# Causal mask by a matmul, a plain maximum, and both norms' scaling on ScalarE, in a transformer layer on one core

## The chip, the cores and the metric

The kernel runs on one core of one Trainium2 chip. The metric is the device time of one execution in microseconds (us). The engines are TensorE (PE, its weight loads PEld), VectorE (DVE), ScalarE (ACT), GpSimd (POOL) and SyncE (SP), which here issues the loads and stores. Each works through its own queue in order and waits for the others on semaphores.

## The reference

One pre-norm transformer layer on x of 8 batches x 512 tokens x 256 channels, float32:

```
x = x + attention(layernorm(x))        # 16 heads of 16, rotary positions, causal mask, softmax
x = x + ffn(layernorm(x))              # silu(x Wg) * (x Wu), hidden 768, then Wd; int weights * 1/127
layernorm(x) = (x - mean) / sqrt(var + 1e-5)    # over the 256 channels, no gain, no offset
```

## The kernel before

A batch (512 tokens) is the unit of work, and the stages of several batches overlap in one software pipeline. One **turn** of the loop is 1152 slots. Each engine runs `turn(b)`, walks the slots and issues the steps whose number in its own table (`MAX_PE`, `MAX_DVE`, `PE_AT`, `ACT_AT`, ...) falls on the slot. So the tables are an order of work written out by hand, one for each engine; they hold no times. Tables named `..._START` order the first batch. In a steady turn TensorE does the scores of one batch, the exponentials' scores and values of another, and the projections and the feed-forward part of others.

**Scores for the row maximum.** Softmax subtracts a row maximum, which is computed by its own pass over q k^T. Float32 scores are made of bf16 products stacked along the contraction (96 rows). `scores_max` writes one PSUM bank of 512 columns, one **unit**: ten units for each group of four heads, 40 to a batch, 320 in all. A unit is one matmul of 512 columns (v = 0, 2), one of 384 and one of 128 (v = 1, 3), or two of 256 (v = 4); columns above the diagonal blocks are not computed. Two banks (`smax`) take turns. `row_max` on VectorE then reads a bank with one custom instruction for each piece, which adds the mask `hide` (0 or -1e30) from SBUF and takes the maximum, and writes the sums back into the bank; a second instruction reads the accumulator. Its end frees the bank: TensorE's next unit for it waits (`s_out`). `split_max`, `turn_max` and `copy_max` turn the maxima into two bf16 rows, which SP copies under the q rows of `q_stack`.

**Exponentials.** `scores_exp` recomputes the scores, transposed, with 98 rows (the two extra rows subtract the maximum), into two banks `sexp`; ScalarE takes exp into `prob`; GpSimd zeroes the masked part (`keep`); `prob_values` multiplies by the values.

**The norms.** `norm_stats` (VectorE) takes mean and variance of four 256-channel pieces, GpSimd's `root` raises var + eps to -0.5 (one instruction on 128x4 numbers), and `norm_apply` (VectorE) does (x - mean) * root in four instructions of 128x256, in SBUF. The first norm (`xt`) is done well ahead, in the batch before's turn; the second (`x2n`, from `res`) lies between `attn_out` (wo) and the feed-forward part: TensorE turns `x2n` with eight 128-column transposes (`x2_turned`), and gate and up follow from it.

## Time and profile before

| | us |
|---|---|
| median of 3 runs | 682.13 (676.73 to 689.88) |
| the profiled execution, its own time | 679.59 |
| its span, first to last instruction | 677.9 |
| TensorE busy | 560.9 (83%) |
| VectorE busy | 499.8 (74%) |
| ScalarE busy | 338.3 (50%) |
| GpSimd busy | 342.5 (51%) |

"Busy" counts the time in which an engine has at least one instruction in flight. A matmul's record is longer than its turn on the array (its tail overlaps the next one), so how long a matmul keeps the next waiting is read from start to start. The granted clock is 1.00 when TensorE has its upper level (2.4 GHz) in the whole of a stretch and falls towards 0.5 where it has the lower one (1.2 GHz). The loop is steady from about 115 us to 549 us; before it the pipeline fills, after it it drains.

### The profile page before, as it was taken

How to read it: one execution, taken by the hardware profiler on the slowest of the kernel's cores; microseconds unless marked ns; L12 is line 12 of the kernel's file. 1: busy time of each engine (PE TensorE's matmuls, PEld its weight loads, DVE VectorE, ACT ScalarE, POOL GpSimd, SP SyncE). 2: the span in 40 equal slices, each digit the busy share in tenths (PEclk: the TensorE clock that was granted, in tenths of full speed). 3: DMA queues.
4: the chain of work that ended last, by engine and by line, in shares of the span. 5: the costliest groups of instructions: out<-in, count | busy, mean ns of one | idle time of the engine just before them, and what ended most of it. 6: DMA issues, size and time to landing. Idle time of an engine off the chain costs nothing.

```text
span 677.9 us, 11511 instructions
## 1 busy us (share of the span) xinstructions
PE 560.9 (83%) x3842; PEld 356.5 (53%) x3842; DVE 499.8 (74%) x1631; ACT 338.3 (50%) x597; POOL 342.5 (51%) x460
## 2 busy tenths in 40 slices
PE   0633876898999899999989898989998999898575
PEld 0420433364655566466647565656655664565354
DVE  5486686889868996799688977898689857961331
ACT  2212342655557455546745655645574665656241
POOL 4363157427833685257733783269426762343122
PEclk9995697899999998998999899989999999999978
DMA  7045214432162334323353227313541245001001
GB/s 263 31 140 179 78 57 147 134 111 94 49 199 68 109 94 141 110 83 109 99 151 110 93 56 211 97 61 95 170 127 49 93 142 152 5 2 50 15 0 34
DMA packets 54830, 67.90 MB, mean 100 GB/s; under 512 B 3312, under 2 KB 45552, under 8 KB 54768
## 3 DMA queue, kind: packets, MB, share of 16 engines
q1 hardware_dynamic: 52608, 63.19, 30.5%
q10 hardware_dynamic: 2160, 3.93, 1.6%
q8 instruction: 33, 0.54, 0.3%
q14 instruction: 29, 0.24, 0.1%
HBM read 37.49 MB, written 29.36 MB: 99 GB/s over the span
## 4 chain that ended last, share of the span: by engine, by line
PE 53%; DVE 34%; issue 3%; ACT 3%; DMA 3%; POOL 2%; SPq 1%; POOLq 0%; DVEq 0%; ACTq 0%
PE work L651 22%; DVE smax L513 11%; PE pvo L743 8%; PE front L651 8%; PE smax L682 7%; PE sexp L719 4%; DVE x2n L497 3%; DVE xt L497 3%; DVE rope L617 2%; DVE rope L614 2%; DVE st L485 2%; DVE row_max L513 2%; ACT prob L407 2%; DMA k_stack<-parts 1%; PE work L664 1%
## 5 line engine op out<-in xcount | busy, mean ns | idle before, releaser
L513 DVE CUSTOM_DVE_ANT_0 smax<-smax,hide 128x512 f32<-128x512 f32 (+3 forms) x512 | 237.7, 515 | 60.9 <-PE smax L682 60.7
L407 ACT ACTIVATE prob<-sexp 128x512 f32<-128x512 f32 x320 | 177.6, 600 | 136.9 <-PE sexp L719 90.5
L322 POOL TENSOR_SCALAR_AFFINE_SELECT prob<-prob 128x256 f32<-128x256 f32 x256 | 103.0, 410 | 213.4 <-ACT prob L407 209.8
L682 PE MATMUL smax<-k_stack,q_stack 96*128 96x512 bf16 (+3 forms) x512 | 123.8, 317 | 39.2 <-DVE row_max L513 29.5
L719 PE MATMUL sexp<-q_stack,k_stack 98*128 98x512 bf16 (+3 forms) x512 | 118.8, 308 | 9.1 <-ACT prob L407 7.4
L682 PEld LDWEIGHTS smax<-k_stack,q_stack 96*128 96x128 bf16 x512 | 40.3, 100 | 89.0 <-DVE row_max L513 54.6
L743 PE MATMUL pvo<-prob,vaug 128*32 128x512 f32 (+3 forms) x1024 | 77.4, 444 | 1.3 <-ACT prob L407 1.3
L360 POOL TENSOR_TENSOR h_lo<-sil,h_hi 128x512 fp32r<-128x512 f32 x48 | 61.4, 1286 | 31.5 <-ACT h_hi L418 31.3
L719 PEld LDWEIGHTS sexp<-q_stack,k_stack 98*128 98x128 bf16 x512 | 41.3, 99 | 57.9 <-ACT prob L407 28.3
L513 DVE DVE_READ_ACCUMULATOR2_ANT row_max<- 128x1 f32 x512 | 70.9, 139 | 0.0
L559 DVE SCALAR_TENSOR_TENSOR sil<-work,sil 128x512 f32<-128x512 f32 x48 | 33.0, 688 | 32.5 <-PE work L651 32.1
L743 PEld LDWEIGHTS pvo<-prob,vaug 128*32 128x32 f32 x1024 | 30.4, 111 | 48.9 <-issue 41.9
L651 PE MATMUL work<-wd_hi,h_hi 128*128 128x256 f32 x192 | 50.7, 300 | 3.1 <-POOL h_lo L360 3.1
L414 ACT ACTIVATE sil<-work 128x512 f32<-128x512 f32 x48 | 28.7, 599 | 48.8 <-PE work L651 48.7
L327 POOL TENSOR_TENSOR rope<-rope,sin_sb 128x512 f32<-128x512 f32 x32 | 40.9, 1280 | 18.0 <-DVE rope L617 17.3
L651 PE MATMUL work<-wd_hi,h_lo 128*128 128x256 f32 x192 | 49.3, 293 | 0.0
L355 POOL TENSOR_TENSOR part<-rope,part 128x512 bf16<-128x512 f32 x32 | 38.5, 1203 | 16.0 <-ACT part L453 16.0
L351 POOL TENSOR_TENSOR rope<-rope,part 128x512 f32<-128x512 f32 x32 | 37.1, 1158 | 15.0 <-ACT part L449 15.0
L651 PE MATMUL work<-x2T_hi,wg_hi 128*128 128x512 f32 x96 | 43.1, 449 | 1.8 <-DVE x2T_lo L503 1.8
L449 ACT ACTIVATE part<-rope 128x512 bf16<-128x512 f32 x32 | 20.2, 631 | 47.7 <-POOL rope L330 47.7
L330 POOL TENSOR_TENSOR rope<-rope 128x512 f32<-128x512 f32 x32 | 41.0, 1282 | 2.5
L651 PE MATMUL work<-x2T_hi,wu_hi 128*128 128x512 f32 x96 | 41.4, 431 | 0.9 <-DVE sil L559 0.8
(98 smaller groups left out, 1067.5 us busy)
## 6 DMA issues: line engine op xcount, KB each, us to landing
parts<-part SPq DMA_DIRECT2D x32, 384.0 KB, 2.4
q_stack<-parts SPq DMA_DIRECT2D x32, 384.0 KB, 4.4
k_stack<-parts SPq DMA_DIRECT2D x32, 384.0 KB, 5.2
parts<-part SPq DMA_DIRECT2D x32, 256.0 KB, 2.5
xt<-x SPq DMA_DIRECT2D x8, 512.0 KB, 3.6
parts<-part SPq DMA_DIRECT2D x32, 128.0 KB, 2.4
res<-x SPq DMA_DIRECT2D x8, 512.0 KB, 3.5
out<-res SPq DMA_DIRECT2D x8, 512.0 KB, 3.4
```

The costliest lines, as they stand in the source:

```text
L322: pool.affine_select(out=v, in_=v, compare_op=ALU.is_ge, fill=0.0, base=0, pattern=[[0, 2], [1, P]], channel_multiplier=-1).then_inc(E["ma ...
L327: pool.tensor_tensor(rope[:, t % 2, 1, :], rope[:, t % 2, 1, :], sin_sb[:, :], ALU.mult)\
L330: pool.tensor_tensor(rope[:, t % 2, 0, :], rope[:, t % 2, 0, :], rope[:, t % 2, 1, :], ALU.add)\
L355: pool.tensor_tensor(part[:, t % 2, (2, 0)[t % 2], :], rope[:, t % 2, 0, :], part[:, t % 2, 1, :], ALU.subtract).then_inc(E["qk_low"], 1)
L360: pool.tensor_tensor(h_lo[:, n, :], sil[:, n % SIL_SLOTS, :], h_hi[:, n, :], ALU.subtract)\
L407: act.activation(prob[:, u, :], sexp[:, k % EXP_BANKS, :], ACT.Exp, scale=DK ** -0.5)\
L497: last = dve.tensor_scalar(dst[:, i, :], src[:, i, :], mv[:, i, 0:1], rs[:, 1, i:i + 1], ALU.subtract, ALU.mult)
L513: return dve.tensor_tensor_reduce(out=keys, in0=keys, in1=hide[:, S - n:S], scale=1.0, scalar=BELOW_ALL, op0=ALU.add, op1=ALU.max, accum_o ...
L651: last = pe.matmul(dst, w(k), m(k), start=k == n == 0, stop=k == k_tiles - 1 and n == len(products) - 1)
L682: return pe.matmul(bank[:, at:at + P * (i + 1)], qs[0:STACK, h, P * i:P * (i + 1)], ks[0:STACK, h, 0:P * (i + 1)], start=True, stop=True)
L719: return pe.matmul(bank[:, at:at + S - P * j], ks[0:rows, h, P * j:P * (j + 1)], qs[0:rows, h, P * j:S], start=True, stop=True)
L743: last = pe.matmul(pvo[32 * c:32 * (c + 1), P * j:S], vaug[:, j, G * g + c, :], p, start=j == 0, stop=j == TT - 1)
```

## The change

1. **Mask on TensorE.** `hide` becomes two equal 128x128 triangles in bf16. Ahead of each unit's scores TensorE multiplies the bf16 identity by `hide` into the diagonal blocks of the bank (`start=True`), 128 columns for v = 0 and 2, 256 columns otherwise, and the scores are accumulated on top (`start=False`). The mask matmul takes over the wait for a free bank. TensorE's fill now waits for `hide`; VectorE's no longer does.
2. **Plain maximum.** VectorE reads a bank with `tensor_reduce`: one instruction for 512 columns, two for 384 and 128, and a single one with two results for the two halves of 256. Nothing is written back into the bank and no accumulator is read.
3. **Scaling on ScalarE.** `norm_stats` also writes -mean (one more 128x4 instruction), GpSimd multiplies it by the root (one more 128x4 instruction behind the first, which waits for it), and ScalarE does root * x + (-mean * root) as an activation with per-partition scale and bias, four of 128x256 for each norm. Its queue now has them between exponentials.
4. **Other tables.** Every order table holds other numbers.

```diff
--- before.py
+++ after.py
@@ -43,42 +43,43 @@
...
-MAX_PE = (434, 453, 515, 516, 551, 569, 579, 633, 659, 679, 704, 727, 736, 773, 786, 795, 837, 842, 865, 875, 877,
...
+MAX_PE = (509, 518, 537, 548, 595, 599, 615, 656, 681, 684, 708, 709, 713, 730, 744, 795, 820, 845, 863, 871, 880,
...
         st2, mv2 = sb("st2", [P, TT, 6], F32), sb("mv2", [P, TT, 2], F32)
-        rs1, rs2 = sb("rs1", [P, 2, TT], F32), sb("rs2", [P, 2, TT], F32)
+        rs1, rs2 = sb("rs1", [P, 3, TT], F32), sb("rs2", [P, 3, TT], F32)
         minus_half = sb("minus_half", [P, TT], F32)
...
         ident, identb = sb("ident", [P, P], F32), sb("identb", [P, P], BF16)
-        hide = sb("hide", [P, S], BF16)
+        hide = sb("hide", [P, 2, P], BF16)
         x2n = sb("x2n", [P, TT, D], F32)
...
         def _(pool):
             pool.memset(ident[:, :], 0.0).then_inc(E["iden"], 1)
-            pool.memset(hide[:, :], 0.0).then_inc(E["hidden"], 1)
+            pool.memset(hide[:, :, :], 0.0).then_inc(E["hidden"], 1)
             pool.memset(ones_col[:, :], 1.0).then_inc(E["ones_col"], 1)
...
             pool.wait_ge(E["hidden"], 1)
-            pool.affine_select(out=hide[:, S - P:S], in_=hide[:, S - P:S], compare_op=ALU.is_ge,
-                               fill=BELOW_ALL, base=0, pattern=[[-1, P]],
+            pool.affine_select(out=hide[:, :, :], in_=hide[:, :, :], compare_op=ALU.is_ge,
+                               fill=BELOW_ALL, base=0, pattern=[[0, 2], [-1, P]],
                                channel_multiplier=1).then_inc(E["hidden"], 1)
...
             def root(b, shift, rs, var, done):
...
                 pool.tensor_tensor(rs[:, 1, :], rs[:, 0, :], minus_half[:, :], ALU.pow).then_inc(done, 1)
+                wait_for(pool, done, 2, b, shift, 1)
+                pool.tensor_tensor(rs[:, 2, :], rs[:, 2, :], rs[:, 1, :], ALU.mult).then_inc(done, 1)
...
                             half = ks[STACK:STACK + MAXROWS, 0:H // 2, :]
-                            pool.wait_ge(E["root1"], 1)
+                            pool.wait_ge(E["root1"], 2)
                             pool.memset(half, -1.0).then_inc(E["ones_low"], 1)
...
+            def norm_apply(b, shift, dst, src, rs, which):
+
+                wait_for(act, E["root" + which], 2, b, shift, 2)
+                for i in range(TT):
+                    last = act.activation(dst[:, i, :], src[:, i, :], ACT.Identity, bias=rs[:, 2, i:i + 1],
+                                          scale=rs[:, 1, i:i + 1])
+                last.then_inc(E["norm" + which], 1)
+
             def values(b, d, i):
...
                         high(b, d, E["aT_full"], E["aT_high"], aT_hi, k, wk[:, k, :])
+                    for d, _ in due(ACT_AT["apply1"], q, b, ACT_START["apply1"]):
+                        norm_apply(b, d, xt, xt, rs1, "1")
                     for d, k in due(ACT_AT["x1T"], q, b, ACT_START["x1T"]):
                         high(b, d, E["x1T_full"], E["x1T_high"], x1T_hi, k, wf[:, :])
+                    for d, _ in due(ACT_AT["apply2"], q, b):
+                        norm_apply(b, d, x2n, res, rs2, "2")
                     for d, k in due(ACT_AT["x2T"], q, b):
...
                 wait_for(dve, E["aggr" + which], 2 * TT, b, shift, 2 * TT)
+                dve.tensor_scalar(rs[:, 2, :], mv[:, :, 0], -1.0, None, ALU.mult)
                 dve.tensor_scalar(rs[:, 0, :], mv[:, :, 1], EPS, None, ALU.add).then_inc(E["var" + which], 1)
-
-            def norm_apply(b, shift, dst, src, mv, rs, which):
-                wait_for(dve, E["root" + which], 1, b, shift, 1)
-                for i in range(TT):
-                    last = dve.tensor_scalar(dst[:, i, :], src[:, i, :], mv[:, i, 0:1], rs[:, 1, i:i + 1],
-                                             ALU.subtract, ALU.mult)
-                last.then_inc(E["norm" + which], 1)
...
             def row_max(b, d, g, u):
                 use, r, v = max_use(g, u), u // 5, u % 5
+                bank = smax[:, use % MAX_BANKS, :]
                 wait_for(dve, E["s_full"], S_USES, b, d, use + 1)
-
-                def most(i, j, at):
-
-                    n = P * (i + 1)
-                    keys = smax[:, use % MAX_BANKS, at:at + n]
-                    return dve.tensor_tensor_reduce(
-                        out=keys, in0=keys, in1=hide[:, S - n:S], scale=1.0,
-                        scalar=BELOW_ALL, op0=ALU.add, op1=ALU.max, accum_out=nm[:, g, i, j:j + 1])
-
                 if v == 4:
-                    most(1, 2 * r, 0)
-                    last = most(1, 2 * r + 1, 2 * P)
-                elif v % 2 == 0:
-                    last = most(3, 2 * r + v // 2, 0)
-                else:
-                    most(2, 2 * r + v // 2, 0)
-                    last = most(0, 2 * r + v // 2, 3 * P)
+                    last = dve.tensor_reduce(nm[:, g, 1, 2 * r:2 * r + 2],
+                                             bank.rearrange("p (h c) -> p h c", h=2), AX.X, ALU.max)
+                else:
+                    h = 2 * r + v // 2
+                    if v % 2 == 0:
+                        last = dve.tensor_reduce(nm[:, g, 3, h:h + 1], bank, AX.X, ALU.max)
+                    else:
+                        dve.tensor_reduce(nm[:, g, 2, h:h + 1], bank[:, 0:3 * P], AX.X, ALU.max)
+                        last = dve.tensor_reduce(nm[:, g, 0, h:h + 1], bank[:, 3 * P:S], AX.X, ALU.max)
                 last.then_inc(E["s_out"], 1)
...
                         norm_stats(b, d, xt, st1, mv1, rs1, "1")
-                    for d, _ in due(DVE_AT["apply1"], q, b, DVE_START["apply1"]):
-                        norm_apply(b, d, xt, xt, mv1, rs1, "1")
                     for d, k in due(DVE_AT["aT"], q, b):
...
                         norm_stats(b, d, res, st2, mv2, rs2, "2")
-                    for d, _ in due(DVE_AT["apply2"], q, b):
-                        norm_apply(b, d, x2n, res, mv2, rs2, "2")
                     for d, t in due(DVE_AT["qk"], q, b, DVE_START["qk"]):
...
-            dve.wait_ge(E["hidden"], 2)
             fill(turn)
...
                 def score(h, i, at):
                     return pe.matmul(bank[:, at:at + P * (i + 1)], qs[0:STACK, h, P * i:P * (i + 1)],
-                                     ks[0:STACK, h, 0:P * (i + 1)], start=True, stop=True)
+                                     ks[0:STACK, h, 0:P * (i + 1)], start=False, stop=True,
+                                     skip_group_check=True)
...
                 if v == 4:
+                    diag = bank.rearrange("p (k c) -> p k c", c=P)[:, 1:4:2, :]
+                    pe.matmul(diag, identb[:, :], hide[:, :, :], start=True, stop=False, skip_group_check=True)
                     score(G * g + 2 * r, 1, 0)
...
                 elif v % 2 == 0:
+                    pe.matmul(bank[:, 3 * P:S], identb[:, :], hide[:, 0, :], start=True, stop=False,
+                              skip_group_check=True)
                     last = score(head, 3, 0)
                 else:
+                    pe.matmul(bank[:, 2 * P:S], identb[:, :], hide[:, :, :].rearrange("p k c -> p (k c)"),
+                              start=True, stop=False, skip_group_check=True)
                     score(head, 2, 0)
...
             pe.wait_ge(E["iden"], 3)
+            pe.wait_ge(E["hidden"], 2)
             pe.wait_ge(E["w_lo"], 1)
```

The three places where the order matters most. First TensorE, from `prob_values` of the third group to the transposes of the second norm (pvo is prob times values, `front` the projections, sexp and smax the two kinds of scores). Before:

```order
L719 MATMUL sexp<-q_stack,k_stack 128x512 [waits t_out,m_in1]
L682 MATMUL smax<-k_stack,q_stack 128x256 [waits s_out]
L682 MATMUL smax<-k_stack,q_stack 128x256
L719 MATMUL sexp<-q_stack,k_stack 128x384 [waits t_out]
L719 MATMUL sexp<-q_stack,k_stack 128x128
...
L719 MATMUL sexp<-q_stack,k_stack 128x512 [waits t_out]
L719 MATMUL sexp<-q_stack,k_stack 128x384 [waits t_out]
L719 MATMUL sexp<-q_stack,k_stack 128x128
L682 MATMUL smax<-k_stack,q_stack 128x512 [waits s_out,stack_in3]
L719 MATMUL sexp<-q_stack,k_stack 128x256 [waits t_out]
L719 MATMUL sexp<-q_stack,k_stack 128x256
L664 MATMUL work<-ident,x2n 128x128 [waits norm2]
```

Now:

```order
L694 MATMUL smax<-hide,identb 128x256 [waits s_out]
L680 MATMUL smax<-k_stack,q_stack 128x384
L680 MATMUL smax<-k_stack,q_stack 128x128
L686 MATMUL smax<-hide,identb 128x2x128 [waits s_out]
L680 MATMUL smax<-k_stack,q_stack 128x256 x2
L724 MATMUL sexp<-q_stack,k_stack 128x512 [waits t_out]
...
L690 MATMUL smax<-hide,identb 128x128 [waits s_out,stack_in3]
L680 MATMUL smax<-k_stack,q_stack 128x512
L694 MATMUL smax<-hide,identb 128x256 [waits s_out]
L680 MATMUL smax<-k_stack,q_stack 128x384
L680 MATMUL smax<-k_stack,q_stack 128x128
L662 MATMUL work<-ident,x2n 128x128 [waits norm2]
```

The line of dots stands for the projection matmuls. Between pvo and the x2n transposes there are now four units of smax, each with its mask matmul, where there were two without; the exponentials' scores ahead of the transposes are fewer by two units (two of the three that remain stand just ahead of the first row shown).

Second, ScalarE at the same place of the turn (sil is the silu of the feed-forward part, part the bf16 pieces of q and k). Before:

```order
L407 ACTIVATE prob<-sexp 128x512 [waits pv_full,t_full]
L407 ACTIVATE prob<-sexp 128x512 [waits t_full] x2
L423 ACTIVATE oT<-pvo 128x512 [waits o_turned,pv_full]
L407 ACTIVATE prob<-sexp 128x512 [waits t_full] x2
L449 ACTIVATE part<-rope 128x512 [waits parts_sent1,qk_rot]
L407 ACTIVATE prob<-sexp 128x512 [waits t_full] x2
L393 ACTIVATE x2T_hi<-work 128x512 [waits x2T_full]
L453 ACTIVATE part<-rope 128x512 [waits qk_rest]
L393 ACTIVATE x2T_hi<-work 128x512 [waits x2T_full]
L407 ACTIVATE prob<-sexp 128x512 [waits t_full] x3
```

Now:

```order
L434 ACTIVATE oT<-pvo 128x512 [waits o_turned,pv_full]
L418 ACTIVATE prob<-sexp 128x512 [waits pv_full,t_full]
L418 ACTIVATE prob<-sexp 128x512 [waits t_full]
L402 ACTIVATE x2n<-res,rs 128x256 [waits root2]
L402 ACTIVATE x2n<-res,rs 128x256 x3
L418 ACTIVATE prob<-sexp 128x512 [waits t_full]
L468 ACTIVATE part<-rope 128x512 [waits qk_rest]
L464 ACTIVATE part<-rope 128x512 [waits parts_sent1,qk_rot]
L396 ACTIVATE x2T_hi<-work 128x512 [waits x2T_full]
L418 ACTIVATE prob<-sexp 128x512 [waits t_full] x3
```

The four activations that write x2n stand behind the first two exponentials of the last head group, and the third exponential stands behind them.

Third, VectorE from the second norm's statistics to the end of its part of the norm. Before:

```order
L492 TENSOR_SCALAR rs<-mv 128x4 [waits aggr2]
L614 TENSOR_TENSOR rope<-front,cos_sb 128x512 [waits qk_low,qk_full]
L617 STREAM_SHUFFLE rope<-front 128x512
L513 ISA smax,row_max<-smax,hide 128x384 [waits s_full]
L513 ISA row_max 128x1
L513 ISA smax,row_max<-smax,hide 128x128
L513 ISA row_max 128x1
L513 ISA smax,row_max<-smax,hide 128x256 [waits s_full]
L513 ISA row_max 128x1
L513 ISA smax,row_max<-smax,hide 128x256
L513 ISA row_max 128x1
L497 TENSOR_SCALAR x2n<-res,mv,rs 128x256 [waits root2]
```

Now:

```order
L507 TENSOR_SCALAR rs<-mv 128x4 [waits aggr2]
L508 TENSOR_SCALAR rs<-mv 128x4
L526 TENSOR_REDUCE row_max<-smax 128x1 [waits s_full]
L527 TENSOR_REDUCE row_max<-smax 128x1
L524 TENSOR_REDUCE row_max<-smax 128x1 [waits s_full]
L613 TENSOR_TENSOR rope<-front,cos_sb 128x512 [waits qk_low,qk_full]
L616 STREAM_SHUFFLE rope<-front 128x512
L526 TENSOR_REDUCE row_max<-smax 128x1 [waits s_full]
L527 TENSOR_REDUCE row_max<-smax 128x1
L519 TENSOR_REDUCE row_max<-smax 128x2 [waits s_full]
```

VectorE's part ends with the two small TENSOR_SCALAR; what was a block of four x2n instructions behind the row maxima is gone, and one custom instruction with its accumulator read has become one TENSOR_REDUCE.

## Rows read from the trace of the kernel before

**Rows 1.** The profile's page: busy us of each engine (share of the span) xinstructions.
```profile
PE 560.9 (83%) x3842; PEld 356.5 (53%) x3842; DVE 499.8 (74%) x1631; ACT 338.3 (50%) x597; POOL 342.5 (51%) x460
```

**Rows 2.** Busy time by stretch: one turn of the loop a row (columns in the header).
```profile
core 0: us, PE busy (x) PEld busy (x) DVE busy (x) ACT busy (x) POOL busy (x), PEclk, DMA share, GB/s
0.00:115.00 115.00, 57.92 (x258) 31.49 (x262) 79.08 (x223) 31.85 (x49) 56.03 (x62) 0.86 0.39 124
...
187.50:259.50 72.00, 65.70 (x482) 42.62 (x482) 60.16 (x203) 41.30 (x75) 41.63 (x57) 1.00 0.36 111
259.50:333.00 73.50, 68.68 (x482) 45.04 (x481) 60.16 (x203) 41.38 (x75) 41.65 (x57) 0.95 0.35 109
...
477.30:549.20 71.90, 65.61 (x483) 42.63 (x482) 58.24 (x194) 41.30 (x75) 40.69 (x56) 1.00 0.33 104
```

**Rows 3.** Waits of TensorE's matmuls, 187.5 to 259.5 us (total, times, longest).
```profile
PE smax L682 <- DVE row_max L513: 3.2, 5, 1.4
PE work L664 <- DVE x2n L497: 1.4, 1, 1.4
```

**Rows 4.** Timeline of TensorE around the second norm (start, length, work; idle before it).
```profile
234.43 0.38 PE L682 MATMUL smax<-k_stack,q_stack 96*128 96x384 bf16 x2
234.65 0.38 PE L719 MATMUL sexp<-q_stack,k_stack 98*128 98x512 bf16 x1
234.87 0.38 PE L682 MATMUL smax<-k_stack,q_stack 96*128 96x512 bf16 x1
...
237.77 0.39 PE L682 MATMUL smax<-k_stack,q_stack 96*128 96x384 bf16 x2 [1.43 <-DVE row_max L513]
```

**Rows 5.** Timeline of VectorE, the same place.
```profile
230.52 0.46 DVE L513 CUSTOM_DVE_ANT_0 smax<-smax,hide 128x256 f32<-128x256 f32 x1
...
230.90 2.98 DVE L497 TENSOR_SCALAR x2n<-res,mv,rs 128x256 f32<-128x256 f32 x4
233.80 0.69 DVE L513 CUSTOM_DVE_ANT_0 smax<-smax,hide 128x512 f32<-128x512 f32 x1
234.41 0.14 DVE L513 DVE_READ_ACCUMULATOR2_ANT row_max<- 128x1 f32 x1
```

**Rows 6.** Timeline of TensorE, 459 us: four small bf16 matmuls, then the next work.
```profile
459.29 0.39 PE L700 MATMUL smax<-identb,row_max_parts 128*8 128x128 bf16 x4
459.61 0.50 PE L651 MATMUL work<-x2T_hi,wu_hi 128*128 128x512 f32 x1
```

**Rows 7.** Groups by line and shape: a bf16 weight load.
```profile
L682 PEld LDWEIGHTS smax<-k_stack,q_stack 96*128 96x128 bf16 x512 | 40.3, 100 | 89.0 <-DVE row_max L513 54.6 <-issue 11.8 <-DMA k_stack<-parts 7.7
```

**Rows 8.** The page's group of the row maxima (number of instructions, busy us, mean ns, idle before).
```profile
L513 DVE CUSTOM_DVE_ANT_0 smax<-smax,hide 128x512 f32<-128x512 f32 (+3 forms) x512 | 237.7, 515 | 60.9 <-PE smax L682 60.7
```

**Rows 9.** Timeline of VectorE, 89 to 91 us: plain reductions, from SBUF.
```profile
89.02 1.74 DVE L566 TENSOR_REDUCE low_most<-wu_lo 128x1 f32<-128x1536 f32 x1
90.68 1.74 DVE L566 TENSOR_REDUCE low_most<-wd_lo 128x1 f32<-128x1536 f32 x1
```

**Rows 10.** Timelines of TensorE and VectorE around the first norm's scaling.
```profile
481.51 2.39 DVE L497 TENSOR_SCALAR xt<-xt,mv,rs 128x256 f32<-128x256 f32 x4
484.62 0.39 PE L682 MATMUL smax<-k_stack,q_stack 96*128 96x512 bf16 x1 [0.83 <-DVE row_max L513]
```

**Rows 11.** Timelines of VectorE and GpSimd: the start, and the last norm.
```profile
12.19 4.64 DVE L497 TENSOR_SCALAR xt<-xt,mv,rs 128x256 f32<-128x256 f32 x4 [0.92 <-POOL rs L310]
...
12.22 3.51 POOL L343 MEMSET k_stack<- 2x4096 bf16 x1
...
643.25 0.17 DVE L492 TENSOR_SCALAR rs<-mv 128x4 f32<-128x4 f32 x1
...
644.55 1.38 DVE L497 TENSOR_SCALAR x2n<-res,mv,rs 128x256 f32<-128x256 f32 x4 [1.13 <-POOL rs L310]
```

**Rows 12.** Timeline of ScalarE, 228.9 us: two activations of 512 columns.
```profile
228.91 1.08 ACT L407 ACTIVATE prob<-sexp 128x512 f32<-128x512 f32 x2
```

**Rows 13.** Timeline of GpSimd around the second norm.
```profile
228.34 1.02 POOL L310 TENSOR_TENSOR rs<-rs,minus_half 128x4 f32<-128x4 f32 x1
```

71 lines of the change are left out of this document (36 added, 35 removed).

## The prediction

> **What bounds the kernel now.** I read the page first, for how full each engine is [rows 1]: TensorE is busy in 83% of the span, VectorE in 74%, ScalarE and GpSimd in half of it. These shares mix a fill, a steady part and a drain, so next I read the busy times by stretch [rows 2]. The turn from 187.5 to 259.5 us has TensorE at full clock: 72.0 us, TensorE busy 65.7, VectorE 60.2. TensorE idles 6.3 us in it. The turn with a clock of 0.95 takes 73.5. In the fill (first 115 us) TensorE is busy for 57.9 us only.
>
> Who it waits for in that turn stands in the waits [rows 3]: 3.2 us in five waits for row maxima and 1.4 us in one for the scaled second norm, 4.6 of the 6.3, all VectorE. The timelines show where. TensorE stands for 1.4 us until x2n is there, goes on for 3 us, and stands again for 1.43 us for a row maximum [rows 4]. VectorE meanwhile works without a gap: it comes to the scaling of x2n late, holds the queue with it for 2.98 us, and only then goes back to the banks [rows 5]. So TensorE has the most work and VectorE, with its blocks of non-attention work, decides when it stalls. Both matter: work added to TensorE costs nearly its whole length, and work taken from VectorE is worth the stalls that it ends, no more.
>
> One reading of the rows is needed below: a score matmul's record is 0.38 us, but the next starts 0.22 us behind it [rows 4]. Each stall is therefore about 0.16 us longer than the idle time shown.
>
> **1. Mask matmuls (TensorE, dearer).** A batch has 40 units: 16 of them get a mask of 128 columns, 24 one of 256, together 8,192 columns. A unit of 512 columns in one matmul takes 0.22 us from start to start, and one of 384 and 128, which needs two weight loads, takes 0.22 us as well [rows 4]. That is 0.43 ns a column with the loads hidden, or 3.5 us a turn, the lower bound, since the columns have to pass. The nearest row for a small bf16 matmul with weights of its own is 0.32 us for four of 128 columns [rows 6], 0.08 each: 16 x 0.08 + 24 x 0.11 (half of 0.22) = 3.9. I take 3.8. The far end is a weight load (0.10 us, [rows 7]) that is not hidden at all, 4.0 us more; it is the second rival. Also, a mask now leads each unit, so a unit that starts late starts its scores 0.05 to 0.1 us later, which is in the 3.8.
>
> **2. Plain maximum (VectorE, cheaper).** Now a unit costs 237.7 / 320 = 0.74 us of VectorE [rows 8]. No row shows a reduction from PSUM. Two from SBUF of 1,536 elements start 1.66 us apart, 1.08 ns an element, and have 1.74 us each [rows 9]. That gives 0.55 us and up to 0.14 fixed for 512: 0.61 to 0.69, and 0.72 to 0.83 for the pair of 384 and 128. Five units (three single instructions, two pairs) then take 3.3 to 3.7 us against 3.7 now. So the gain is 0 to 3.4 us of VectorE a turn; I take 2.5, as the spacing is a row of this very instruction. If PSUM makes it slower than that, it could be a loss of 1 us. The bank comes free a little earlier too: now 0.75 us after the start (0.69, then the accumulator read, [rows 5]), then about 0.68, and for the two halves of 256 the same 0.68 where two instructions took some 0.85.
>
> **3. Scaling on ScalarE.** VectorE loses 2.98 us [rows 5] and 2.39 us [rows 10] a turn and gets two instructions of 128x4, 0.17 us each [rows 11]. With part 2 it goes from 60.2 to about 52.6 us a turn. ScalarE gets eight activations of 256 columns. Two of 512 take 1.08 us, 0.49 from start to start [rows 12], so one of 256 lies between 0.25 and 0.49. I take the upper end, 2.0 us for four: fixed time doesn't shrink with the columns, and the scale and the bias are now read from memory. ScalarE rises from 41.3 to 45.3 of 72 us, far from full. The Trainium skill (ScalarE: Activation LUTs, "What ACT_TABLE_LOAD costs") gives 186 ns and 0.833 ns a column, 93 ns more for each per-partition operand, and 93 ns of overlap: an estimate of 0.49 us each, the same 2.0 us; half of it would have made the last norm 1 us cheaper. No run here shows an activation with two such operands.
>
> The path to x2n: GpSimd's power (1.02 us, [rows 13]) ended at 229.36, and VectorE took up the scaling at 230.90 and ended at 233.88: 4.5 us. Now GpSimd's product follows: between 0.17 us (VectorE on that shape, [rows 11]) and 1.02 (GpSimd's own power), I take 0.5. Then ScalarE needs 2.0, with 0.2 for two handovers: 2.7 us. So x2n comes 1.8 us earlier. TensorE in turn reaches the transposes 0.4 us later: two units of smax more (0.44), four masks (0.4), two units of exponentials' scores fewer (0.44). Both stalls in [rows 4] should go: the first as x2n is there, the second as VectorE has no block of 2.98 us to catch up with. That is 1.4 + 1.4 + 0.3 for the tails = 3.1 us. The first norm's block ends in a stall of 0.83 us [rows 10]; with its tail, 1.0. Of the remaining waits for row maxima (3.2 - 1.43 - 0.83 = 0.9) I take half, 0.5, for part 2. Stalls removed: 4.6 us a turn.
>
> **Sum.** A turn: + 3.8 - 4.6 = - 0.8 us. There are 6 full turns between 115 and 549 us and a shorter one behind them: 6.5 x 0.8 = 5.2. Fill: the first scaling took 4.64 us, beside a memset on GpSimd of 3.51, where 1.38 do with GpSimd idle [rows 11]. ScalarE's 2.0 and the product 0.5 save 2.1, the second batch's some 0.4; its masks fall where TensorE has room. That is - 2.5. Drain: the last norm has nothing beside it; 1.38 become 2.0 + 0.5 + 0.1, + 1.2 us. In all - 6.5, and 679.6 - 6.5 = **673 us**. The sum is made against the profiled execution (679.59), which is 2.5 us under the median of 682.13. Its own range is 662 to 682, from the bounds of the masks (3.5 to 3.9), the maxima and the product.
>
> **Rivals.** *VectorE was the pacer (faster).* Its blocks delay more than the stalls that follow at once; with 8 us less of it a turn, all of TensorE's idle time goes. A turn is then 65.7 + 3.8 - 1.0 (tails of records that now overlap) = 68.5, 3.5 less: 6.5 x 3.5 = 23 and the 1.3 of both ends, 655 us. For it: 4.6 of 6.3 us are waits for VectorE. Against: waits for exponentials stay, and so do the loads of the stacks.
>
> *The masks' weight loads show (slower).* Each mask brings two loads back to back, the identity and the queries, with only 53 to 107 ns of columns between them, and a load's record is 0.10 us [rows 7]. If 0.1 us shows at each, a turn is 40 x 0.1 = 4.0 us longer than forecast: + 3.2 x 6.5 = 21, less 1.3, 699 us. It decides from 0.12 us a mask upwards on average (4.8 / 40; I have 0.095). Against it: 0.08 in [rows 6]. The Trainium skill (TensorE: Matmul & The Clock Gate, "Back-to-back issue gap") has both a load and its matmul set the spacing, about 81 ns for 128 columns, where the columns alone would give 56. By that the sum would hold at 3.9 for the masks and would be 3.5 by columns alone; [rows 6] agree with the 81.
>
> *The second norm is as late as before (no change).* ScalarE's queue holds the scaling between exponentials, GpSimd's power and product stand behind rope work, and the third exponential waits behind the scaling. If the 1.8 us are eaten up, the first stall stays and 3.0 us are removed, not 4.6: + 0.8 x 6.5 = 5, less 1.3, 683 us.
>
> **Numbers.** Forecast 38%, pacer 22%, loads 20%, late norm 20%. Over 2% is about what a measurement of this kernel tells from no change: under 668.5 or over 695.8 us. Faster: the pacer's 22 and a third of the forecast's, 34%. Slower: most of the loads' and a little of the others', as every table is new, 22%. The rest, 44%, is in between. The range of 8 in 10 reaches to both outer rivals: 652 to 700 us.
>
> **What would show it.** Mask matmuls with the next start 0.08 (128 columns) and 0.11 us (256) behind; 0.2 or more means the loads show. TENSOR_REDUCE of 512 columns with the next VectorE start 0.6 us behind; 0.7 would undo part 2. Each x2n activation 0.5 us; x2n transposes with no idle time ahead. VectorE near 53 and TensorE near 69 us busy in a turn of 71.2. The prediction is wrong in its core if TensorE's waits in a turn stay above 4 us, whoever causes them, or if they fall to nothing.

## The result and the profile after

| | before | after |
|---|---|---|
| median, us | 681.98 (676.73 to 689.88) | 649.83 (649.24 to 652.13) |
| ratio | | 0.9547, 95% interval 0.9502 to 0.9591 |
| span of the profiled execution, us | 677.9 | 647.5 |
| up to the start of the first second norm's scaling (x2n) | 158.7 | 148.2 |
| the five turns behind it | 362.0 | 342.0 |
| the two shorter intervals, to the last x2n | 123.8 | 122.8 |
| from the last x2n to the end | 33.4 | 34.6 |

The kernel is 32 us faster where 9 were forecast (682.1 to 673; the sum itself had 6.5), and the time lies under the range's low end of 652. Medians are over all runs; ratios and intervals, here and below, leave out a few clearly slower executions. The table splits the 30.4 us between the two spans: 10.5 in the fill, 20.1 in the five steady turns (4.0 each, forecast 0.8), 1.0 behind them, and 1.3 given back at the end.

The page's busy times and its chain of waits, after (they answer to [rows 1]):
```profile
PE 567.9 (88%) x4162; PEld 381.6 (59%) x4162; DVE 434.0 (67%) x1007; ACT 369.0 (57%) x661; POOL 346.7 (54%) x476
PE 65%; ACT 16%; DVE 8%; POOL 4%; issue 3%; DMA 2%; SPq 1%; POOLq 0%; DVEq 0%
```
The chain leads through VectorE for 8% of the span. TensorE's 320 more instructions are the masks. Its busy time is 7.0 us higher than before, but that is not their price, as the rest changed too: the same kernel without them (no_mask below) has 546.3 us, 21.6 less, where their length from start to start is 3.7 us in each of 8 batches, 29.6.

Busy times by stretch, after (columns as in [rows 2]):
```profile
0.00:113.80 113.80, 66.31 (x346) 37.46 (x347) 75.18 (x149) 41.11 (x68) 59.49 (x68) 0.81 0.44 139
...
250.80:319.20 68.40, 67.45 (x523) 46.52 (x522) 51.12 (x125) 44.98 (x83) 41.95 (x58) 1.00 0.39 117
```
TensorE idles 0.95 us of a turn of 68.4, where it idled 6.3 of 72.0. VectorE went from 60.16 to 51.12. Each of the five turns takes 68.4 us at full clock; before, one had a clock of 0.95 and took 73.5.

What TensorE's matmuls still wait for, 250.8 to 319.2 us (as [rows 3]):
```profile
PE smax L694 <- DVE row_max L527: 0.3, 1, 0.3
PE sexp L724 <- ACT prob L418: 0.2, 1, 0.2
```
TensorE's timeline around the second norm, after (as [rows 4]):
```profile
283.84 0.27 PE L694 MATMUL smax<-hide,identb 128*128 128x256 bf16 x1
283.95 0.38 PE L680 MATMUL smax<-k_stack,q_stack 96*128 96x384 bf16 x2
...
286.28 0.23 PE L690 MATMUL smax<-hide,identb 128*128 128x128 bf16 x1
286.35 0.38 PE L680 MATMUL smax<-k_stack,q_stack 96*128 96x512 bf16 x1
...
287.11 0.66 PE L662 MATMUL work<-ident,x2n 128*128 128x128 f32 x4
```
A mask of 256 columns holds the array for 0.11 us (283.84 to 283.95), one of 128 for 0.07. The record shows no idle time ahead of the transposes of x2n; before, the place had two stalls of 1.4 us. A short gap is hidden there all the same: the pair in front starts at 286.68 and takes 0.22, the transposes start at 287.11, so TensorE stood for some 0.2 us under the tail of a record.

The same place on GpSimd, ScalarE and VectorE (the first two rows are GpSimd's, the third ScalarE's):
```profile
282.23 1.02 POOL L311 TENSOR_TENSOR rs<-rs,minus_half 128x4 f32<-128x4 f32 x1 [0.34 <-DVE rs L508]
283.33 0.20 POOL L313 TENSOR_TENSOR rs<-rs 128x4 f32<-128x4 f32 x1
284.97 2.08 ACT L402 ACTIVATE x2n<-res,rs 128x256 f32<-128x256 f32 x4
286.76 0.69 DVE L524 TENSOR_REDUCE row_max<-smax 128x1 f32<-128x512 f32 x1 [0.88 <-PE smax L680]
287.37 0.55 DVE L526 TENSOR_REDUCE row_max<-smax 128x1 f32<-128x384 f32 x1
287.84 0.28 DVE L527 TENSOR_REDUCE row_max<-smax 128x1 f32<-128x128 f32 x1
```
ScalarE needs 2.08 us for four, the product 0.20, a reduction of 512 columns 0.61 from start to start. From the end of the power (283.25) to that of x2n (287.05) 3.8 us pass, where 2.7 were forecast: ScalarE has two exponentials in its queue first and comes to the scaling 1.4 us after the product. TensorE lost only the 0.2 us above to it. VectorE now waits for TensorE here (0.88 us), not the other way round.

### The profile page after: what moved, and what is told of

The parts are those of the page before. It is cut to its first block, busy times and chain, and to the rows that moved or that the text cites. A ratio compares the mean times of both kernels' runs of the same rounds, so it can differ in the third digit from the quotient of the medians.

```text
span 647.5 us, 11607 instructions
## 1 busy us (share of the span) xinstructions
PE 567.9 (88%) x4162; PEld 381.6 (59%) x4162; DVE 434.0 (67%) x1007; ACT 369.0 (57%) x661; POOL 346.7 (54%) x476
## 4 chain that ended last, share of the span: by engine, by line
PE 65%; ACT 16%; DVE 8%; POOL 4%; issue 3%; DMA 2%; SPq 1%; POOLq 0%; DVEq 0%
PE work L649 23%; PE sexp L724 9%; PE pvo L748 9%; PE front L649 8%; PE smax L680 7%; ACT prob L418 7%; ACT x2n L402 2%; ACT xt L402 2%; PE pvo L668 2%; PE smax L705 1%; PE work L662 1%; DVE row_max L524 1%; PE smax L694 1%; PE front L662 1%; ACT part L468 1%
## 5 line engine op out<-in xcount | busy, mean ns | idle before, releaser
L418 ACT ACTIVATE prob<-sexp 128x512 f32<-128x512 f32 x320 | 178.6, 599 | 33.2 <-PE sexp L724 30.5
L524 DVE TENSOR_REDUCE row_max<-smax 128x1 f32<-128x512 f32 x128 | 87.9, 687 | 78.2 <-PE smax L680 78.0
L680 PE MATMUL smax<-k_stack,q_stack 96*128 96x512 bf16 (+3 forms) x512 | 122.1, 310 | 0.0
L526 DVE TENSOR_REDUCE row_max<-smax 128x1 f32<-128x384 f32 x128 | 70.5, 551 | 20.9 <-PE smax L680 20.8
L680 PEld LDWEIGHTS smax<-k_stack,q_stack 96*128 96x128 bf16 x512 | 51.7, 101 | 13.0 <-issue 0.7
L330 POOL TENSOR_TENSOR rope<-rope,sin_sb 128x512 f32<-128x512 f32 x32 | 42.6, 1332 | 24.2 <-DVE rope L616 23.6
L464 ACT ACTIVATE part<-rope 128x512 bf16<-128x512 f32 x32 | 20.1, 628 | 57.0 <-POOL rope L333 57.0
L434 ACT ACTIVATE oT<-pvo 128x512 f32<-128x512 f32 x32 | 19.1, 597 | 57.4 <-PE pvo L748 57.4
L649 PE MATMUL work<-wd_hi,h_hi 128*128 128x256 f32 x192 | 47.9, 289 | 3.0 <-POOL h_lo L363 3.0
L562 DVE SCALAR_TENSOR_TENSOR sil<-work,sil 128x512 f32<-128x512 f32 x48 | 33.1, 690 | 24.0 <-PE work L649 23.7
L519 DVE TENSOR_REDUCE row_max<-smax 128x2 f32<-128x512 f32 x64 | 43.8, 684 | 4.3 <-PE smax L680 4.2
L649 PE MATMUL work<-wd_hi,h_lo 128*128 128x256 f32 x192 | 46.6, 283 | 0.0
L649 PE MATMUL work<-x2T_hi,wg_hi 128*128 128x512 f32 x96 | 41.0, 427 | 1.6 <-DVE x2T_lo L512 1.4
```

The costliest lines, as they stand in the source:

```text
L330: pool.tensor_tensor(rope[:, t % 2, 1, :], rope[:, t % 2, 1, :], sin_sb[:, :], ALU.mult)\
L418: act.activation(prob[:, u, :], sexp[:, k % EXP_BANKS, :], ACT.Exp, scale=DK ** -0.5)\
L519: last = dve.tensor_reduce(nm[:, g, 1, 2 * r:2 * r + 2], bank.rearrange("p (h c) -> p h c", h=2), AX.X, ALU.max)
L524: last = dve.tensor_reduce(nm[:, g, 3, h:h + 1], bank, AX.X, ALU.max)
L526: dve.tensor_reduce(nm[:, g, 2, h:h + 1], bank[:, 0:3 * P], AX.X, ALU.max)
L649: last = pe.matmul(dst, w(k), m(k), start=k == n == 0, stop=k == k_tiles - 1 and n == len(products) - 1)
```

## The experiments

Each group shared its runs of the kernel before (medians 681.1, 682.3, 682.2 and 681.8 us); the ratios are to those. A turn is the time from one second norm's scaling to the next. "Masks" are the mask matmuls, "tables" the numbers that set the order of every engine's queue.

### First group: which part carries the gain

Three theories run through the expectations. "Pacer": the amount of VectorE's work sets TensorE's stalls. "Blocks": only the two scaling blocks on VectorE do. "Order": the new tables removed the stalls.

*new_order*: the code before with the new tables, the scalings on VectorE at the places that the new tables give ScalarE's.
```diff
-MAX_PE = (434, 453, ... ; DVE_AT = dict(... apply1=(-587,) ... apply2=(2388,) ...
+MAX_PE = (509, 518, ... ; DVE_AT = dict(apply1=(-747,), apply2=(2340,), ...
```


> The kernel before with the changed kernel's order tables alone (the two scalings stay on VectorE, just ahead of the place that ScalarE's table had; second norm behind its statistics). VectorE has 60 us of work a turn, no mask matmuls. Theory pacer (TensorE's stalls come from the amount of VectorE's work): 682 us, within 8. Theory order (the new tables removed the stalls): the changed kernel's 650 less 3.7 x 7 for the masks, 620 to 640 us. Theory blocks (only the two scaling blocks on VectorE matter): near 680 as well.

Measured 684.7 us, ratio 1.0015 (0.9970 to 1.0061): no gain. That contradicts the theory "order" and leaves "pacer" and "blocks". Its first x2n is at 150.4 us, so the fill's 8 us are there, and its turns of 72 to 75 give them back.

*old_order*: the changed code with the old tables, both scalings moved to ScalarE at their old places.
```diff
-ACT_AT = dict(apply2=(2295,), apply1=(-747,), ...
+ACT_AT = dict(apply2=(2388,), apply1=(-587,), ...    # and all other tables as before
```


> The changed kernel with the order tables of the kernel before (scalings on ScalarE in the places where VectorE had them). Pacer: 650 to 660 us. Order: above 690 us, since the masks' 25 us are added and no stall goes. Blocks: 650 to 660 us.

Measured 703.0 us, ratio 1.0283 (1.0202 to 1.0364): slower, as only "order" had it. The largest wait of TensorE, 366 to 441 us:
```profile
PE work L661 <- ACT x2n L401: 3.0, 1, 3.0
```
At the old place the scaling stands in ScalarE's queue behind three exponentials and a copy of `oT`, for the first of which ScalarE itself idles 1.5 us; it starts 3.8 us after its input is there (383.53 to 387.31). So the *late norm* rival is real where the scaling isn't placed anew.

*scale_dve*: all of the change, but both scalings back on VectorE.
```diff
-  act.activation(dst[:, i, :], src[:, i, :], ACT.Identity, bias=rs[:, 2, i:i + 1], scale=rs[:, 1, i:i + 1])
+  dve.tensor_scalar(dst[:, i, :], src[:, i, :], mv[:, i, 0:1], rs[:, 1, i:i + 1], ALU.subtract, ALU.mult)
```


> The changed kernel with both scalings back on VectorE, masks and plain maximum kept, new tables. VectorE then has 51.1 + 5.4 - 0.3 = 56 us a turn. Pacer: in the middle between 650 and 682, 662 to 668 us. Blocks: most of the stalls come back, 675 to 685 us, as the masks stay. Order: 650 us.

Measured 673.3 us, ratio 0.9859 (0.9785 to 0.9933), 23.5 more than the change; "blocks" had 675 to 685, "pacer" 662 to 668. TensorE's waits in a turn of it, 360 to 431 us, name other tiles than the norms':
```profile
PE front L645 <- DVE rope L612: 1.7, 1, 1.7
PE work L645 <- POOL h_lo L361: 1.4, 1, 1.4
```
Yet each stands right behind a block of four scalings, as VectorE's timeline has it (the waits end at 369.67 and 398.76):
```profile
366.19 2.17 DVE L498 TENSOR_SCALAR x2n<-res,mv,rs 128x256 f32<-128x256 f32 x4
...
368.90 0.71 DVE L612 STREAM_SHUFFLE rope<-front 128x512 f32<-128x512 f32 x1
...
392.45 3.33 DVE L498 TENSOR_SCALAR xt<-xt,mv,rs 128x256 f32<-128x256 f32 x4
...
396.03 0.67 DVE L554 SCALAR_TENSOR_TENSOR sil<-work,sil 128x512 f32<-128x512 f32 x1
```
The rope work that frees TensorE's bank comes behind the first block, and the product `sil` behind the second; ScalarE (396.74) and GpSimd (397.44 to 398.70) pass the latter on as `h_hi` and `h_lo`. new_order waits for the same two, 1.9 and 1.8 us, in the same way.

*custom_max*: the scalings and tables of the change, but the maximum as before, the custom instruction with the mask in SBUF, and no masks.
```diff
-  pe.matmul(bank[:, 3 * P:S], identb[:, :], hide[:, 0, :], start=True, stop=False, ...)
-  last = dve.tensor_reduce(nm[:, g, 3, h:h + 1], bank, AX.X, ALU.max)
+  last = most(3, h, 0)    # tensor_tensor_reduce with hide, as before
```


> The changed kernel with the custom maximum of before (mask added by VectorE from SBUF) and no mask matmuls; scalings on ScalarE, new tables. VectorE has about 55.5 us a turn, TensorE 3.7 us less than in the changed kernel. Pacer: 650 to 665 us, half of the stalls come back and the masks' 25 us go. Blocks: all stalls stay away, 622 to 628 us. Order: 622 to 628 us.

Measured 647.0 us (645.7 to 647.1), ratio 0.9476 (0.9406 to 0.9547). Masks and plain maximum together add 2.8 us to it. All three theories missed (650 to 665, or 622 to 628): they priced the masks at 25 us. The gain comes from the scaling together with the tables.

### Second group: the lattice of masks and maxima

*mask_custom* (the masks and the custom instruction, which adds zeros), *no_mask* (plain maximum, no masks, so that it takes in the hidden keys of the diagonal blocks), *mask_twice* (each mask issued twice), *dve_load* (one reduction of 128 columns more behind each row maximum, 40 a turn).
```diff
+  in1=zeros[:, S - n:S]                                                # mask_custom
-  pe.matmul(diag, identb[:, :], hide[:, :, :], start=True, ...)        # no_mask
+  pe.matmul(diag, identb[:, :], hide[:, :, :], start=False, ...)       # mask_twice, a second time
+  dve.tensor_reduce(scrap[:, g, u:u + 1], ident[:, :], AX.X, ALU.max)  # dve_load
```


> The changed kernel with mask matmuls kept, but VectorE reads the banks with the custom instruction of before, which adds zeros from SBUF; scalings on ScalarE. Both engines carry their dearer form: TensorE as changed, VectorE about 55.5 us a turn. Pacer: 665 to 675 us. Blocks: 650 to 655 us.

> The changed kernel without the mask matmuls, so that the row maximum is also taken over the masked keys of the diagonal blocks. Theory that TensorE is the bound now: 40 masks a turn at 0.066 (128 columns) and 0.11 us (256) are 3.7 us a turn, over 7 turns 26 us: 624 us. Theory that something else holds the turn just below 68 us (VectorE, ScalarE's exponentials): 640 to 650 us.

> The changed kernel with each mask matmul issued twice (it adds the mask twice, which hides the same keys). Masks priced by their columns with hidden weight loads: + 3.7 us a turn, 650 + 26 = 676 us. Weight loads that show (rival loads): the second has the same weights, still 676 or more. If TensorE had room: under 660 us.

> The changed kernel with one more reduction of 128 columns from SBUF on VectorE behind each unit's maximum, 40 a turn at 0.2 us, 8 us a turn: VectorE is back at 59 us of work, in small pieces, nothing else is touched. Pacer: 672 to 690 us. Blocks: 650 to 655 us, small pieces cost nothing. Order: 650 to 655 us.

| kernel | us | ratio (95%) |
|---|---|---|
| mask_custom | 659.5 (658.0 to 659.6) | 0.9698 (0.9631 to 0.9765) |
| no_mask | 638.6 (637.8 to 639.1) | 0.9388 (0.9322 to 0.9453) |
| mask_twice | 665.7 (665.3 to 666.4) | 0.9792 (0.9724 to 0.9859) |
| dve_load | 669.3 (668.5 to 669.5) | 0.9837 (0.9769 to 0.9905) |

One turn of each. custom_max:
```profile
353.53:421.15 67.62, 65.04 (x481) 42.83 (x480) 54.13 (x197) 44.91 (x83) 41.95 (x58) 1.00 0.41 118
```
mask_custom:
```profile
360.06:429.19 69.13, 67.91 (x522) 46.34 (x522) 54.13 (x197) 45.08 (x83) 41.88 (x59) 1.00 0.39 116
```
no_mask:
```profile
348.37:415.11 66.74, 64.72 (x482) 42.84 (x481) 51.10 (x125) 44.77 (x83) 41.79 (x59) 1.00 0.41 119
```
mask_twice:
```profile
363.26:433.88 70.62, 70.07 (x562) 49.93 (x561) 51.42 (x126) 45.30 (x84) 41.97 (x59) 1.00 0.38 113
```
dve_load:
```profile
366.27:436.53 70.26, 68.34 (x521) 46.22 (x520) 57.87 (x166) 45.04 (x83) 42.01 (x58) 1.00 0.39 113
```
First number the turn, second TensorE's busy time, fourth VectorE's.

**The masks cost less than their length.** From start to start a batch's masks take 16 x 0.065 + 24 x 0.11 = 3.7 us. From no_mask to the change the turn grows by 1.7 (66.74 to 68.40): TensorE's busy time by 2.7, and its idle time falls by 1.1 (2.02 to 0.95). The idle time that they use up is mostly TensorE's waits for exponentials, 1.4 us a turn in no_mask and 0.2 in the change. The missing 1.0 fits time in which the array stood and a record's tail covered it, though no run isolates it: a score matmul's record is 0.38 us while the next can start after 0.22, so a gap under 0.16 us shows as busy. With the custom instruction they add 1.5 (67.62 to 69.13). Second copies, as long from start to start as the first, add 2.2, with less idle time left. In the whole kernel the first set costs 11.2 us (12.4 with the custom instruction), the second 15.8. The expectations of 624 and 676 us for no_mask and mask_twice, the masks at full length, both missed.

**The plain maximum pays.** It takes 3.0 us of VectorE from a turn (54.13 to 51.12) and 9.6 us from the kernel with masks, 8.4 without. The two parts therefore nearly cancel: 12.4 - 9.6 = 2.8 us.

**VectorE's amount is part of the price, not all of it.** 6.8 us of small reductions in a turn (51.12 to 57.87) lengthen it by 1.9. At that rate the 9.0 us less of VectorE from before to after would explain 2.5 of 3.6 us, and that sum would leave out the masks' 1.7. VectorE at 57.87 in a turn of 70.3 is nearly as busy as before (60.16 in 72.0). The whole kernel pays more than its turns show: dve_load is 19.5 us slower than the change, near the pacer's 672 and far from the 650 to 655 of "blocks". By the spans, the five turns hold 9.4 of it, the fill 7.2 (first x2n at 155.4, not 148.2) and the two intervals behind the turns 3.6. For 55.5 us more of busy VectorE (489.5 against 434.0) that is 0.35 us each; at this rate the 65.8 us less from before to after would be worth 23 us. That is an estimate from work added to a full pipeline, but it says that VectorE's amount explains much of the gain, above all outside the steady turns.

### Third group: the scaling without the new tables, and a mixture

*old_scale*: the code and tables before, only the scalings moved to ScalarE, x2n earlier (place 2332, not 2388). *old_order2*: old_order with that place. *first_dve*: the change with the first norm's scaling back on VectorE. *mask_halves*: the change, but masks and plain maximum only in the 8 units of a batch that hold two halves of 256 columns; the other 32 take the custom instruction.
```diff
-DVE_AT = dict(... apply1=(-587,), ... apply2=(2388,), ...     # old_scale
+ACT_AT = dict(apply2=(2332,), apply1=(-587,), ...
+DVE_AT = dict(apply1=(-747,), ...                             # first_dve
+if v == 4: (masks, tensor_reduce)   else: most(...)           # mask_halves
```


> The kernel before, with its own tables, and only the scalings moved to ScalarE; the second one stands between the second and third exponential of the last head group, as in the changed kernel (no mask matmuls, custom maximum). Theory that the blocks on VectorE were the stalls, whatever the tables: turns of 68 to 69 us, 655 to 662 us. Theory that the scaling pays only with tables made for it (the masks' old_order kernel was slower than before): turns of 72 us or more, 678 us or above.

> The changed kernel with the tables of the kernel before, as old_order, but the second norm's activations earlier on ScalarE, between the second and third exponential of the last head group. If the late place of the scaling (TensorE waited 3.0 us for x2n a turn there) was what made old_order slow: 703 less 3.0 x 6.5 = 683 us or better. If the tables don't fit mask and scores otherwise: 695 us or more.

> The changed kernel with the first norm's scaling back on VectorE and the second left on ScalarE. Tells the two blocks apart: moving both back cost 23.5 us. If the second norm's block, on the path to the feed-forward part, carries it: 650 to 656 us. If the first one does, or both by their length: 661 to 668 us.

> The changed kernel (new tables, scalings on ScalarE) with the mask matmul and the plain maximum only in the units of two halves of 256 (8 of 40 a turn), where one reduction replaces two custom instructions; the other units as before the change. Against the kernel with the custom maximum everywhere (647.0 us): VectorE 8 x 0.16 = 1.3 us less a turn, TensorE 0.9 us more. By the costs of the lattice (0.24 us of turn for 1 us of VectorE, 0.45 for 1 us of masks) no change, 646 to 649 us; if short chains of bank and maximum count more, 642 to 645 us.

| kernel | us | ratio (95%) | turn |
|---|---|---|---|
| old_scale | 668.8 (667.5 to 670.7) | 0.9812 (0.9768 to 0.9855) | 69.5 |
| old_order2 | 675.3 (672.9 to 681.3) | 0.9921 (0.9881 to 0.9962) | 70.3 |
| first_dve | 660.2 (659.1 to 662.6) | 0.9699 (0.9657 to 0.9741) | 69.7 |
| mask_halves | 644.8 (644.2 to 646.0) | 0.9466 (0.9429 to 0.9503) | 67.6 |

A turn of old_scale, and TensorE's waits in it:
```profile
366.70:436.20 69.50, 65.42 (x481) 42.51 (x481) 55.70 (x197) 44.61 (x83) 41.74 (x59) 1.00 0.38 115
```
```profile
PE smax L686 <- DVE row_max L521: 1.5, 4, 0.5
PE sexp L723 <- ACT prob L417: 1.0, 3, 0.5
PE front L655 <- DVE rope L621: 0.6, 2, 0.3
```
The scaling on the old tables, with this new place, is worth 13.4 us (at the old place it was only run together with the masks). The waits for row maxima fell from 3.2 to 1.5 and that for x2n is gone, as forecast; a turn is 2.6 us shorter than one of 72.1, and 2.9 than the mean of the five (forecast for this part 4.1). On the old tables masks and plain maximum add 6.6 us (old_order2), 0.8 a turn. Between old_order and old_order2 the place of four activations in one queue is worth 27.6 us, the largest effect of moving one step here.

The first norm's scaling is worth 10.4 us of the change (first_dve; its 660.2 is just under the 661 to 668 expected if both blocks count), the second's the other 13.1 of scale_dve's 23.5. Of scale_dve's two waits only the one for `h_lo` is left in first_dve (1.4 us), behind the one block that is left.

mask_halves beats the kernel with the change by 5.1 us. It takes the plain maximum only where that makes one instruction of two and saves both accumulator reads. Its turn is custom_max's. That it is 2.3 us under custom_max is within what the two groups of runs can tell (644.2 to 646.0 against 645.7 to 647.1).

### Fourth group: the fill, and the place on VectorE

*before_fill*: the kernel before, with the new places of the weights' splitting on VectorE. *old_scale_fill*: old_scale with all new tables of the fill. *scale_dve2*: scale_dve with the scalings at places near the old ones.
```diff
+DVE_WEIGHTS = (-918, -605, -334, 416, 725); DVE_CASTS = (-873, -71, 317)         # before_fill, old_scale_fill
+PE_START, ACT_START, DVE_START, POOL_START, SP_START, ACT_WEIGHTS of the change  # old_scale_fill
-DVE_AT = dict(apply1=(-747,), apply2=(2340,), ...
+DVE_AT = dict(apply1=(-587,), apply2=(2360,), ...                                # scale_dve2
```


> The kernel before with the changed kernel's VectorE places of the weight casts and low parts alone (two tables of eight numbers). In the fill these stood ahead of the third rope product (40.1 us before, 35.1 in the changed kernel). If that order alone is the fill's gain: 674 to 678 us; if the engines' other tables are needed with it: 680 to 684 us.

> The kernel old_scale (before, with both scalings on ScalarE, old tables; 668.8 us), with the changed kernel's tables for the first batch and the weights only (the START, WEIGHTS and CASTS tables); the steady part's tables stay old. If the 8 to 9 us that the changed kernel is ahead at its first second norm (148 against 158 us) come from the order of the fill: 660 to 662 us, the first x2n near 150 us, turns unchanged at 69.5. If they come from VectorE's lighter work there: 667 to 669 us.

> The kernel scale_dve (changed kernel, both scalings on VectorE, 673.3 us) with the two scalings at the distance from their users that the kernel before had: the first at slot -587, away from GpSimd's feed-forward subtractions, the second 20 slots later. If the 23.5 us that moving them back cost are the blocks themselves: 668 us or above. If they are my placing of the first (its four took 3.3 us a turn there against 2.4 before): 655 to 662 us.

| kernel | us | ratio (95%) | first x2n |
|---|---|---|---|
| before_fill | 680.8 (677.4 to 683.7) | 0.9992 (0.9956 to 1.0027) | 159.7 |
| old_scale_fill | 665.2 (661.4 to 667.3) | 0.9746 (0.9661 to 0.9832) | 150.2 |
| scale_dve2 | 690.9 (690.4 to 696.5) | 1.0139 (1.0064 to 1.0214) | 152.6 |

The fill's tables bring the first x2n 7.9 us forward (158.1 in old_scale), and the weights' places alone do nothing. Of the 7.9 the kernel keeps 3.6: the last interval grows from 62.9 to 65.9 us, the end behind it from 33.1 to 35.6. VectorE in the fill shows what is moved. Before:
```profile
31.65 3.47 DVE L621 MEMSET k_stack<- 2x4096 bf16 x1 [0.91 <-issue]
35.16 2.39 DVE L469 CAST prob<-prob 128x1536 f32<-128x1536 int32 x2
37.47 2.70 DVE L463 TENSOR_TENSOR wg_lo<-prob,wg_hi 128x1536 fp32r<-128x1536 f32 x1
40.09 0.68 DVE L614 TENSOR_TENSOR rope<-front,cos_sb 128x512 f32<-128x512 f32 x1
```
After:
```profile
24.56 1.74 DVE L478 TENSOR_TENSOR wg_lo<-prob,wg_hi 128x1536 fp32r<-128x1536 f32 x1
26.22 2.02 DVE L484 CAST prob<-prob 128x1536 f32<-128x1536 int32 x1
...
30.40 3.47 DVE L620 MEMSET k_stack<- 2x4096 bf16 x1 [0.91 <-issue]
35.05 0.69 DVE L613 TENSOR_TENSOR rope<-front,cos_sb 128x512 f32<-128x512 f32 x1 [1.18 <-POOL part L358]
```
The weights' casts and differences went into time in which VectorE waits; the third rope product starts at 35.05, not 40.09. Not all of that is the tables': it starts at 37.90 in old_scale, where VectorE has only lost the scalings, and at 34.69 in old_scale_fill. In before_fill it moves too (38.46), and the first x2n doesn't.

scale_dve2 is 17.6 us slower than scale_dve by the places of two blocks of four instructions. TensorE's waits in one turn of it:
```profile
PE smax L686 <- DVE row_max L519: 3.0, 1, 3.0
PE smax L686 <- DVE row_max L516: 1.5, 1, 1.5
```
One stands right behind each block of four scalings (a block ends at 231.9, the scores start again at 232.7; the other ends at 268.0, and they start at 268.7): 4.5 us a turn, where dve_load's 6.8 us in forty pieces lengthened the turn by 1.9. The long wait costs more than itself: ahead of it the granted clock is 1.00, from 235 to 238 us it is 0.50, from 241 on 1.00 again. So TensorE is busy for 70.1 us of such a turn, where the change has 67.5 for the same matmuls. How long a block is depends on its place (groups of scale_dve and of scale_dve2, the same instruction):
```profile
L498 DVE TENSOR_SCALAR xt<-xt,mv,rs 128x256 f32<-128x256 f32 x32 | 28.0, 933 | 3.2 <-POOL rs L311 3.2
L498 DVE TENSOR_SCALAR x2n<-res,mv,rs 128x256 f32<-128x256 f32 x32 | 15.9, 556 | 1.1 <-POOL rs L311 1.1
```
```profile
L498 DVE TENSOR_SCALAR x2n<-res,mv,rs 128x256 f32<-128x256 f32 x32 | 28.0, 936 | 1.1 <-POOL rs L311 1.1
L498 DVE TENSOR_SCALAR xt<-xt,mv,rs 128x256 f32<-128x256 f32 x32 | 17.8, 617 | 1.1 <-POOL rs L311 1.1
```
The xt scaling takes 933 ns at one place and 617 at the other, x2n 556 and 936. On ScalarE both take 0.59 to 0.60 everywhere.

## Where the time came from

The rows come from different groups of runs, whose kernels before differ by 1.1 us.

| step | us | its gain |
|---|---|---|
| before (third group) | 682.2 | |
| both scalings on ScalarE (old_scale) | 668.8 | 13.4 |
| all new tables on top (custom_max) | 647.0 | 21.7 |
| masks and plain maximum on top (the change) | 649.8 | -2.8 |

The tables' 21.7 us, by the profiled executions of old_scale and custom_max (22.7 between their spans): first x2n 158.1 and 150.6 (7.6 us); five turns 347.6 and 338.3 (9.4, or 1.9 each); the two intervals behind them 129.0 and 123.1 (5.8); the end alike. The order of adding matters: the tables without the scaling give nothing (new_order 684.7, with the scalings at one pair of places, and scale_dve2 shows what places can do), with it 21.7. With the masks and the plain maximum already there, the scaling on the new tables is worth 23.5 (scale_dve), without them 684.7 - 647.0 = 37.7. These are interactions, so no single share belongs to a part alone.

## Why the prediction was wrong, point by point

A turn was forecast 0.8 us shorter and is 4.0 shorter (mean of five, 72.4 to 68.4). By the runs, added in the order of the table above: scaling -2.9 (forecast -4.1), tables -1.9 (0), masks and maxima +0.8 (+3.3). In the whole kernel: scaling -13.4 (forecast about -28), tables -21.7 (0), masks and maxima +2.8 (about +21). The parts depend on each other, so these are the shares of this one order.

- **Prices of single instructions: right.** Masks 0.065 and 0.11 us from start to start (I had 0.08 and 0.11), reduction 0.61 (0.61 to 0.69), four activations 2.08 (2.0), product 0.20 (0.5, range 0.17 to 1.02), VectorE 51.1 us a turn (52.6), no recorded wait for x2n, no stall behind it. The path to x2n was not right: 3.8 us for 2.7, by 1.4 us in ScalarE's queue. The Trainium skill's price (ScalarE: Activation LUTs, "What ACT_TABLE_LOAD costs"), from which I had estimated 0.49 us, is borne out: the trace has 2.08 for four. The Trainium skill's spacing of about 81 ns for a matmul of 128 columns (TensorE: Matmul & The Clock Gate, "Back-to-back issue gap") isn't for these masks, each of them alone ahead of a longer matmul: they take 0.06 to 0.07 us (286.28 to 286.35), so here the measurement decides. The *loads* rival falls with it.
- **Step "each mask costs its whole length" (+3.8 us a turn): failed.** Measured +1.5 to +1.7 a turn. TensorE wasn't the bound at every moment; part of the idle time, and gaps hidden under records' tails, took them up. My sentence that work added to TensorE costs nearly its whole length rested on a busy time of 65.7 of 72.0, which by the working above can hold about 1 us of such gaps. Parts 1 and 2 together were put at 3.3 (3.8 less 0.5) and measured +0.8.
- **Step "the new tables count as nothing": failed, and the largest single term of the miss (21.7 us).** I took from them only the reach of the transposes (+0.4 us), without a reason for putting the rest at nothing. Together with the scaling they give 1.9 us a turn, 7.6 in the fill (forecast of the whole fill: 2.5, all for the scaling, which brings old_scale's first x2n only 0.6 us forward) and 5.8 behind the turns. The trace of before had the sign: VectorE's timeline in the fill shows 8.4 us of memset and weight splitting (31.65 to 40.09) just ahead of the third rope product, which the new order partly moves. I didn't read it. It would not have been enough, as before_fill gains nothing by that move alone.
- **Step "scaling to ScalarE": mechanism right, size too large.** The stalls at both norms went, and the blocks on VectorE are what made them (scale_dve, first_dve and scale_dve2 have their waits right behind them); 2.6 to 2.9 us a turn on the old tables, forecast 4.1. On the new tables the turn is 71.2 to 72.8 without it and 68.4 with it.
- **Drain:** +1.3, forecast +1.2, but by luck. old_scale and custom_max do the last norm's scaling on ScalarE too, and from there to the end take 33.1 and 33.2 us, against before's 33.4 and 34.6 with the change. So the scaling does not account for the longer end.
- **The rival *pacer* came nearest, with half of the reason.** Its turn of 68.5 was measured as 68.4, and TensorE's waits fell almost to nothing, which I had named as the sign that the forecast is wrong in its core. Its 655 us for the kernel was still 5 too many. It laid the whole gain on the 8 us less of VectorE. dve_load puts 6.8 of them back and loses 1.9 us a turn (0.28 each), 19.5 in the kernel; scale_dve puts 4.9 back in two blocks and loses 3.7 a turn (0.75 each), 23.5 in the kernel. In a steady turn long blocks are the dearer kind; in the fill and behind the turns the amount counts too.

**Open:** which entries of the tables bring the 1.9 us a turn. They were only tried all together or the fill's alone. That the last interval differs by 3 to 9 us between kernels (56.9 before, 62.6 in before_fill, 65.9 in old_scale_fill) has no explanation here. Nor has the weight of VectorE's amount in the fill (7.2 us in dve_load), which no run takes apart.

## What to carry to other kernels

Where a change moves a block of work and also reorders the queues, cost the order as a term of its own: look in the timeline for what stands ahead of the first consumer, and run the new order with the old code and the old order with the new. Work on a nearly full TensorE is priced by the idle time and the gaps under record tails that are left for it, so the first addition is cheaper than the second (11.2 and 15.8 us here). Of a second engine ask first how long its longest block is at the moment when others wait, and behind it how much it does in all. A wait's name is not its cause: look at what stood in the releasing engine's queue just ahead.
